# Inverse row transform of a Fourier layer: eight TensorE tiles of 64 rows by 32 columns in place of four of 128 by 32

## What was changed

The images of a quad are laid in the two halves of the partitions (`V` rows 0 to 39 and 64 to 103), so that a product contracts over 64 rows and streams 64 columns. A step now has 64 products (8 channels, 4 column groups, 2 row groups) and fills a pair of banks; there are 16 steps, and both VectorE and ScalarE evict one bank of each. The third `channels` product moves from before the transform into `finish`. `out_pair`, a new helper, numbers the banks of `finish` by octet.

```diff
-        Y_RING, F2_RING, S_RING, Z_RING = (2, 3, 6, 7), (4, 5, 1, 7), (0, 2, 3, 6), (2, 3)
+        Y_RING, F2_RING, S_RING, Z_RING = (2, 3, 6, 7), (4, 5, 1, 7), (0, 2, 3, 6), (2, 0)
         OUT_PAIRS = (4, 6, 0)
+        def out_pair(n):
+            return OUT_PAIRS[n % 8 % 3]
...
-        def z_step(n):
-            qd, k = divmod(n, 8)
-            dst = Z[0:VR, :].rearrange("p (h r o) -> p h r o", h=HW, r=J)[:, :, qd % 2::2]
-            return dst[:, :, :, 4 * k:4 * k + 4], bank(Z_RING[n % 2])[0:VR, :].rearrange("p (o r h) -> p h r o", o=4, r=2)
+        def z_step(n, r):
+            qd, k = divmod(n, 4)
+            dst = Z.rearrange("p (h r o) -> p h r o", h=HW, r=J)[:, :, 2 * r + qd % 2, 8 * k:8 * k + 8]
+            return dst, bank(Z_RING[n % 2] + r).rearrange("p (o h) -> p h o", o=8)
...
-                eng.dma_start(V[qd][KR * kr:KR * kr + KR, c0:c0 + MODES * CH], src).then_inc(v_loaded[qd], 16)
+                eng.dma_start(V[qd][64 * r:64 * r + KR, c0:c0 + MODES * CH], src).then_inc(v_loaded[qd], 16)
...
-                def back_over_h(qd, steps=range(8)):
+                def back_over_h(qd, steps=range(4)):
                     pe.wait_ge(v_loaded[qd], 64 * (l + 1))
                     for k in steps:
-                        n = 8 * qd + k
+                        n = 4 * qd + k
                         if n >= 2:
-                            pe.wait_ge(z_act if n % 2 else z_dve, l * 16 + n // 2)
-                        for c in range(4):
+                            pe.wait_ge(z_dve, l * 16 + n - 1)
+                            pe.wait_ge(z_act, l * 16 + n - 1)
+                        for c in range(8):
                             for part in range(4):
-                                c0 = part // 2 * MODES * CH + (4 * k + c) * MODES
-                                m = mm(bank(Z_RING[n % 2])[32 * part:32 * part + 32, 128 * c:128 * c + 128],
-                                       V[qd][:, c0:c0 + 32], back_h[:, 128 * part:128 * part + 128], start=True, stop=True)
+                                i, rr = divmod(part, 2)
+                                c0 = i * MODES * CH + (8 * k + c) * MODES
+                                for r in range(2):
+                                    rows = slice(64 * r, 64 * r + 64)
+                                    m = mm(bank(Z_RING[n % 2] + (r ^ i))[32 * part:32 * part + 32, 64 * c:64 * c + 64],
+                                           V[qd][rows, c0:c0 + 32], back_h[rows, 64 * rr:64 * rr + 64], start=True, stop=True)
                         m.then_inc(z_ps, 1)
...
-                        if 2 <= k < 7:
-                            pe.wait_ge(x_ready, l * 32 + 24 + 2 * n - 2)
+                        if 1 <= k < 7:
+                            if k >= 2:
+                                pe.wait_ge(x_ready, l * 32 + 24 + 2 * n - 2)
                             channels(n + 1)
...
                 channels(1)
-                channels(2)
                 back_over_h(0)
                 back_over_h(1)
-                back_over_h(2, range(2))
+                back_over_h(2, range(1))
                 finish(0)
                 pe.wait_ge(x_ready, l * 32 + 24 + 14)
                 channels(8)
-                channels(9)
-                back_over_h(2, range(2, 8))
+                back_over_h(2, range(1, 4))
                 back_over_h(3)
                 pe.wait_ge(x_ready, l * 32 + 24 + 16)
-                channels(10)
+                channels(9)
                 finish(1)
```

More of the change, by code:

```diff
@@ L52, in dft_tables @@
     back_h = np.zeros((128, 2, HW))
-    rows = back_h[:2 * KR].reshape(2, 4, 2, 5, 2, HW)
     back_w = np.zeros((128, 2, HW))
@@ L58, in dft_tables @@
         h6[i, :, 1, 0, :, i], h6[i, :, 1, 1, :, i] = sin, cos
-        rows[0, :, i, :, i], rows[1, :, i, :, i] = cos.T.reshape(4, 5, HW), -sin.T.reshape(4, 5, HW)
+        rows = back_h[64 * i:64 * i + KR].reshape(4, 2, 5, 2, HW)
+        rows[:, 0, :, 0], rows[:, 1, :, 0] = cos.T.reshape(4, 5, HW), -sin.T.reshape(4, 5, HW)
+        rows[:, 0, :, 1], rows[:, 1, :, 1] = sin.T.reshape(4, 5, HW), cos.T.reshape(4, 5, HW)
         back_w[64 * i:64 * i + MODES, i], back_w[64 * i + 32:64 * i + 32 + MODES, i] = (twice * cos.T)[W_MODES], (-twice * sin.T)[W_MODES]
@@ L63, in dft_tables @@
             over_w[i, :, odd, 0, :, i // 2, i % 2], over_w[i, :, odd, 1, :, i // 2, i % 2] = cos[:32, odd::2], -sin[:32, odd::2]
[L64 to L67, removed]
     return {"t_over_w": over_w.reshape(128, J * KR), "t_over_h": over_h.reshape(128, 4 * KR),
-            "t_back_h": np.concatenate([real, imag, crossed(real), crossed(imag)], axis=1),
+            "t_back_h": back_h.reshape(128, 128),
             "t_back_w": back_w.reshape(128, 128),
@@ L95, in take @@
             return arena[:, top[0] - n:top[0]]
-        over_w, over_h, back_h, back_w = take(J * KR), take(4 * KR), take(512), take(128)
+        over_w, over_h, back_h, back_w = take(J * KR), take(4 * KR), take(128), take(128)
         cwb = take(129)
@@ L197, in build @@
         WARM = (3, 1, 11, 3, 1, 4, 1, 1)
-        FC1_PAIRS, FC2_BANK = (6, 0, 4), 2
+        FC1_PAIRS, FC2_BANK = (0, 4, 6), 2
         def fc_block(n):
@@ L299, in s_part @@
             return s[:, a * 640:a * 640 + 640].rearrange("p (o y) -> p o y", o=CH)[:, :, 8 * tt:min(8 * tt + 8, MODES)]
-        def z_step(n):
-            qd, k = divmod(n, 8)
-            dst = Z[0:VR, :].rearrange("p (h r o) -> p h r o", h=HW, r=J)[:, :, qd % 2::2]
-            return dst[:, :, :, 4 * k:4 * k + 4], bank(Z_RING[n % 2])[0:VR, :].rearrange("p (o r h) -> p h r o", o=4, r=2)
+        def z_step(n, r):
+            qd, k = divmod(n, 4)
+            dst = Z.rearrange("p (h r o) -> p h r o", h=HW, r=J)[:, :, 2 * r + qd % 2, 8 * k:8 * k + 8]
+            return dst, bank(Z_RING[n % 2] + r).rearrange("p (o h) -> p h o", o=8)
         def load_v(eng, qd, i):
-            for kr in range(2):
-                p0 = 8 * kr + 4 * (qd // 2) + 2 * i + qd % 2
+            for r in range(2):
+                p0 = 8 * r + 4 * (qd // 2) + 2 * i + qd % 2
                 src = S[p0:p0 + 113:16, :].rearrange("p (a f) -> p a f", a=5)
                 c0 = i * MODES * CH
-                eng.dma_start(V[qd][KR * kr:KR * kr + KR, c0:c0 + MODES * CH], src).then_inc(v_loaded[qd], 16)
+                eng.dma_start(V[qd][64 * r:64 * r + KR, c0:c0 + MODES * CH], src).then_inc(v_loaded[qd], 16)
         tail_w = W_ALL[:, 0:TAIL_WORDS]
@@ L918, in channels @@
                             rows, cols = (slice(64 * b, 64 * b + 64) for b in (a, a ^ i))
-                            m = mm(bank8(OUT_PAIRS[n % 3] + i)[cols], cw[rows, rows], xcols(n, i)[rows],
+                            m = mm(bank8(out_pair(n) + i)[cols], cw[rows, rows], xcols(n, i)[rows],
                                    start=True, stop=False)
@@ L939, in finish @@
                                     q, cols = slice(64 * i, 64 * i + 64), slice(64 * a, 64 * a + 64)
-                                    m = mm(bank(OUT_PAIRS[n % 3] + i)[cols, 64 * h:64 * h + 64],
+                                    m = mm(bank(out_pair(n) + i)[cols, 64 * h:64 * h + 64],
                                            Z[q, z0 + 64 * a:z0 + 64 * a + 64], back_w[q, q], start=False, stop=h == 7)
@@ L1033, in _ @@
                     if n % 8 == 0:
-                        for m in range(2 * n + 1, 2 * n + 16, 2):
-                            act.wait_ge(z_ps, l * 32 + m + 1)
-                            dst, src = z_step(m)
+                        for m in range(n, n + 8):
+                            act.wait_ge(z_ps, l * 16 + m + 1)
+                            dst, src = z_step(m, 1)
                             nc.scalar.activation(dst, src, ACT.Identity).then_inc(z_act, 1)
                     act.wait_ge(o_ps, l * 32 + 2 * n + 2)
-                    b = OUT_PAIRS[n % 3]
+                    b = out_pair(n)
                     dst = x[:, 1024 * n:1024 * n + 1024].rearrange("p (h i w) -> p h i w", i=2, w=HW)
@@ L1133, in _ @@
                         dst = Xt[0:M, tt * 1280:(tt + 1) * 1280].rearrange("p (x k r i) -> p r x k i",
-                                                                           x=MODES, k=4, r=2)
+                                                                           x=MODES, k=2, r=2)
                         for ri in range(2):
@@ L1147, in _ @@
                 dve.wait_ge(a_spread, l * 6 + 6)
[L1148 to L1154, removed]
+                for n in range(16):
+                    if n == 8:
+                        dve.wait_ge(o_ps, l * 32 + 16)
+                    dve.wait_ge(z_ps, l * 16 + n + 1)
+                    dst, src = z_step(n, 0)
+                    nc.vector.tensor_copy(dst, src).then_inc(z_dve, 1)
                 if l + 1 < LAYERS:
```

## The computation

```python
def _spectral_conv(x, w):                       # M1 = M2 = 20
    x_ft = jnp.fft.rfft2(x, norm='ortho')
    out = jnp.einsum('bixy,ioxy->boxy', x_ft[:, :, :M1, :M2], w.astype(x_ft.dtype))
    out_ft = jnp.zeros((B, w.shape[1], H, W // 2 + 1), dtype=x_ft.dtype)
    out_ft = out_ft.at[:, :, :M1, :M2].set(out)
    return jnp.fft.irfft2(out_ft, s=(H, W), norm='ortho')
...
for sw, cw, cb in ((sw0, cw0, cb0), (sw1, cw1, cb1), (sw2, cw2, cb2), (sw3, cw3, cb3)):
    x1 = _spectral_conv(x, sw)
    x2 = jnp.einsum('bchw,oc->bohw', x, cw) + cb[None, :, None, None]
    x = _gelu(x1 + x2)
```

## Where the time went without the edit

| what | number |
|---|---|
| time, median of 3 runs | 664.07 us (661.41 to 670.96) |
| profiled execution: its own time / span of its slowest core | 664.72 us / 662.9 us |
| TensorE matmul busy, share of the span | 559.9 us, 84% |
| VectorE, ScalarE, GpSimd busy | 41%, 40%, 38% |
| chain that ended last: L910, L940, L873, L919 | 20%, 9%, 8%, 7% of the span |
| eviction of a step of L910 on VectorE (L1154), on ScalarE (L1038) | 692 ns, 598 ns |
| one `channels` product (L919, 8 matmul records) on the chain | 1.09 us |
| granted TensorE clock, mean of the core | 0.93 |
| instructions / DMA queue of instructions | 28,505 / 106 packets, 1.74 MB |

### One profiled run, no edit

How to read it: one execution, slowest core, us unless ns; L and a number is a source line. 1 busy time by engine, 2 the same in 40 slices (tenths; PEclk the granted TensorE clock), 3 DMA queues, 4 the chain that set the end, 5 groups by cost and what they waited for, 6 DMA issues and landing times.

```text
span 662.9 us, 28505 instructions; the slowest of 8 cores (651.2 to 662.9 us)
## 1 busy us (share of the span) xinstructions
PE 559.9 (84%) x13517; PEld 422.4 (64%) x13517; DVE 270.3 (41%) x431; ACT 265.7 (40%) x402; POOL 251.1 (38%) x141
## 2 busy tenths in 40 slices
PE   5378596989889798999887999888889999987994
PEld 2137594867679587768876777888577742233563
DVE  4279854303284520237362023637211100068547
ACT  0366320253572124448211434731134467742542
POOL 2286824345580624657060665626000000035001
PEclk8597799899999979999898999989899999978987
DMA  3500002310000131000014100000510000000000
GB/s 90 148 21 2 18 31 64 100 44 4 5 7 3 47 116 45 4 4 8 3 27 137 44 4 4 9 3 23 161 62 5 4 3 0 1 0 1 0 1 16
DMA packets 7353, 21.04 MB, mean 32 GB/s; under 512 B 1028, under 2 KB 2436, under 8 KB 7076
## 3 DMA queue, kind: packets, MB, share of 16 engines
q1 hardware_dynamic: 6788, 18.39, 9.1%
q10 hardware_dynamic: 384, 0.82, 0.5%
q0 software_dynamic: 64, 0.00, 0.1%
HBM read 12.40 MB, written 0.26 MB: 19 GB/s over the span
## 4 chain that ended last, share of the span: by engine, by line
PE 63%; DVE 11%; POOL 8%; issue 6%; DMA 6%; ACT 2%; SPq 2%; ACTq 0%; DVEq 0%; POOLq 0%
PE ps L910 20%; PE ps L940 9%; PE ps L873 8%; PE ps L919 7%; POOL modes L279 6%; PE ps L982 5%; PE ps L853 4%; DMA arena<-x 3%; DMA modes<-modes 3%; PE ps L968 2%; PE ps L896 2%; DVE arena L1078 2%; DVE modes L279 2%; ACT arena L1043 2%; PE ps L371 1%
## 5 line engine op out<-in xcount | busy, mean ns | idle before, releaser
L279 POOL TENSOR_TENSOR modes<-arena 128x1024 f32<-128x1024 f32 x56 | 133.1, 2412 | 81.2 <-ACT arena L1043 43.9
L910 PE MATMUL ps<-arena,modes 128*32 128x128 f32 x4096 | 130.2, 284 | 14.7 <-DMA modes<-modes 13.0
L910 PEld LDWEIGHTS ps<-arena,modes 128*32 128x32 f32 x4096 | 114.5, 114 | 35.0 <-DMA modes<-modes 16.5
L1154 DVE COPY arena<-ps 128x512 f32<-128x512 f32 x64 | 44.3, 692 | 180.3 <-PE ps L910 110.4
L853 PE MATMUL ps<-arena 128*64 128x80 f32 x2048 | 82.0, 245 | 26.9 <-DVE arena L1078 26.5
L853 PEld LDWEIGHTS ps<-arena 128*64 128x64 f32 x2048 | 79.1, 148 | 31.1 <-DVE arena L1078 21.6
L940 PEld LDWEIGHTS ps<-arena 64*64 64x64 f32 x4096 | 76.5, 135 | 33.6 <-issue 32.5
L1043 ACT ACTIVATE arena<-ps,arena 128x1024 f32<-128x1024 f32 x64 | 70.4, 1115 | 62.3 <-PE ps L940 62.3
L1078 DVE STREAM_TRANSPOSE arena<-modes 128x1024 f32<-128x1024 f32 x64 | 75.1, 1219 | 49.7 <-ACT arena L1043 38.2
L1038 ACT ACTIVATE arena<-ps 128x512 f32<-128x512 f32 x64 | 38.3, 598 | 135.4 <-PE ps L910 135.4
L940 PE MATMUL ps<-arena 64*64 64x64 f32 x4096 | 78.0, 219 | 9.9 <-issue 9.7
(11 more groups left out here) (139 smaller groups left out, 479.7 us busy)
## 6 DMA issues: line engine op xcount, KB each, us to landing
modes<-modes SPq DMA_DIRECT2D x56, 100.0 KB
arena<-sw SPq DMA_DIRECT2D x8, 640.0 KB, 4.7
arena<-x SPq DMA_DIRECT2D x5, 512.0 KB
arena<-tail_w SPq DMA_DIRECT2D x1, 1804.5 KB, 9.9
modes<-sw SPq DMA_DIRECT2D x4, 320.0 KB, 3.9
modes<-modes ACTq DMA_DIRECT2D x8, 100.0 KB
arena<-cwb SPq DMA_DIRECT2D x4, 64.5 KB, 1.9
arena<-x SPq DMA_DIRECT2D x1, 256.0 KB, 23.0
```

Source lines behind the costliest of these rows:

```text
L279: ops.tensor_tensor(halves[e % 6].rearrange("p (h w) -> p h w", w=32), src[:, 0], src[:, 1], ALU.subtract if odd else ALU.add).then_inc(do ...
L910: m = mm(bank(Z_RING[n % 2])[32 * part:32 * part + 32, 128 * c:128 * c + 128], V[qd][:, c0:c0 + 32], back_h[:, 128 * part:128 * part + 128 ...
L1154: nc.vector.tensor_copy(dst, src).then_inc(z_dve, 1)
```

## A guess before measuring

The prediction took instruction packets feeding TensorE in the inverse row transform as the bound: 9 to 26 us more a layer, plus about 1.1 us for the channels product, some 14 us a layer, 56 us in all, giving 720 us, range 662 to 775.

## Timing with the edit

The edit cost 16.7% of the run time.

The changed kernel takes 779.47 us (771.16 to 786.34, 4 runs) against 667.17 us: 1.167 times as long, 95% interval 1.148 to 1.186 (the 786.34 us run fell in the chip's slower state, and the ratio is of the others). The profiled execution took 777.47 us, with a span of 775.7 us.

A forecast was written before the change was run, and what follows sets the result against it.

The forecast's parts named there:

- the stops in the column transform of the kernel before: TensorE stops for "issue" after exactly 128 pairs, 2.84 us of work then 0.89 us of nothing; read as code arriving per packet.
- at about 2.8 us a packet: Inverse row transform: 16 instruction packets a layer at 2.6 to 3.7 us each; with the channels product, some 14 us more a layer.
- The third channels product: Formerly done while TensorE waited for the V loads, it moves onto the path: about 1.1 us a layer.
- The buffered code of about 2 us: Row transform: code already buffered takes about 2 us off the 42 to 59 us of packets a layer.
- The other side: Code comes several packets ahead, all eight tiles run together: 15 us less a layer, about 608 us; faster by over 2%: 0.15.
- the 0.95 us assumed: Row transform: a step of about 0.95 us would consume 128 pairs of weight load and matmul.

## Review

### Why the prediction was right in direction and too small

**The main cause: instructions arrive too slowly for records this short.** The change halves the columns of a product and doubles the products, so the row transform needs 2,048 matmul records a layer in place of 1,024, each with a weight load. The code came in packets of 128 records, about 3.8 us apart, and TensorE stood still until the next was there: 116.5 us of idle time for "issue" in a kernel that became 112 us slower. Those 116.5 us are 60 stops, and each ended 1.2 to 1.6 us after an instruction packet had landed. With the old tiles and only the records doubled the kernel took 778.91 us, with 100.4 us of the loss in the row transform; with the new tiles, as many columns and the records halved again (half of the channels left out) it took 658.67 us, against 667.25 us for the kernel before on that chip.

**What was right.** The prediction read the stops in the column transform of the kernel before, after exactly 128 records and with no semaphore behind them, as code that had not arrived, and forecast that the row transform would meet them. The reading holds: the 13 such stops over 0.3 us there ended 1.3 to 1.5 us after an instruction packet had landed. The row transform did meet them, 128 records at a time, and the instruction packets rose by 32, which for 8,232 more instructions is one per 257.

**The step that failed: "at about 2.8 us a packet".** The prediction gave 2.6 to 3.7 us and took 2.8 as likeliest, on the supposition that a packet comes sooner when the work on the last is shorter. Measured, the transform took 243.0 us for 4 times 16 packets, 3.80 us each. Between 1.56 and 2.08 us of work had no say in it: bursts of either length were followed by the next at the same distance, 3.56 to 3.85 us in one layer. The DMA records show why: a packet started to move 1.0 us or more after a burst had begun, took about 1.1 us, and was followed by the next burst about 1.4 us after it landed. Its start followed the beginning of the burst and not the end, so work that ended sooner brought it no sooner. The kernel before already had a spacing of 3.73 us with only 2.84 us of work in it, which should have been the likeliest value. So a layer's transform took 60.8 us where about 43 were forecast, against 33.0 us in the kernel before (30.5 by the prediction): it grew by 27.8 us and not by 12. Over four layers the difference is some 62 us; the gap between 720 and 779 us is 59. During the V loads single packets came later still: in the first layer two bursts began 6.47 us apart, with the DMA engines 44 to 57% busy, which the prediction had left out; the packet between them started 4.07 us after the first burst and then took 0.88 us.

**The smaller terms.** The third channels product was priced at 1.1 us a layer. Outside the row transform the span grew by 1.6 us in all (112.8 less 111.2), where 4.4 were forecast; but TensorE's stops for code in the column transform fell at the same time from 9.7 to 5.4 us, and its records rose from 78.0 to 84.2 us, so what the product itself cost is not shown. The buffered code of about 2 us was about right: after the wait for the V loads the first stop came after 148 to 216 records, which fits the rest of a packet and one whole packet.

**What the prediction did not see, and what cost little.** The mean granted clock fell from 0.93 to 0.81, as bursts of 1.5 us with stops of 2 us went by; work in a burst then took 2.08 us in place of 1.56. But with the old tiles and doubled records the clock stayed at 0.93 and the kernel was as slow; and in the third layer the spacing was the same at either clock, so the slower work went into the stop. At most about 11 us are left for the clock and the tiles in the transform, 243.0 us against 232.3 us with the old tiles.

**The other side.** The prediction put the time without the stops at 608 us. With the new tiles, as many columns and a quarter of the records (three channels of four left out) the kernel took 605.43 us: the streaming gain is real. For the change as written that figure was too hopeful. At a clock of 1.00, with code at hand, its records started 10.0 to 10.6 ns apart on average within a burst, so 128 of them are 1.28 to 1.36 us and not the 0.95 us assumed. An estimate from that is some 21 us for a layer's 16 steps, unstopped, and not 15.

Not settled is what fills the parts of a spacing of about 3.6 us in which the packet does not move: 1.0 us or more before it starts and about 1.4 us after it has landed. The DMA engines hold it for about 1.1 us (1.2% of 16 times 775.7 us, over 138 packets). That only one packet is fetched ahead, when the one before is begun, fits the first stops, the constant spacing and the start of each packet just after a burst's, but was not tried by itself. The Trainium skill ("Runtime: NRT & Kernel Launch", Instruction fetch mechanics) describes such a refill in blocks of 256 instructions and says "The cost of crossing a 16 KiB boundary is one DMA tail-bump, mostly hidden". The block size agrees with the 128 pairs between stops; "mostly hidden" does not hold here, where the crossings cost 116.5 us.

### What to carry to other kernels

Before cutting products smaller, count the instructions: here 128 pairs of weight load and matmul had to carry about 3.8 us of work, or TensorE waited for code. Look in the profile for "issue" stops after a constant number of records; their spacing, and not something that shrinks with the work between them, is the price of the next packet. If smaller tiles are wanted, lengthen the moving side so that the number of records falls as the array's use rises, as 256 columns did here (in a kernel that left out three channels of four).

### What the runs showed of the hardware

- The spacing of code packets hardly depends on what their instructions do: in the third layer they were 3.47 to 4.02 us apart for bursts of 2.02 us at a clock of 1.00, 3.56 to 3.85 us for bursts of 1.56 to 2.08 us, and 4.24 to 4.28 us for bursts of 2.34 and 3.48 us (eight tiles, 128 columns). Over the whole row transform of the changed kernel the spacing ran from 3.31 to 6.89 us.
- A packet of 16,384 bytes started to move 1.0 us or more after the burst before had begun, took 0.9 to 1.4 us, and TensorE went on 1.2 to 1.6 us after it had landed (60 stops of the changed kernel's row transform). In the longest spacings, with loads of data keeping the DMA engines 42 to 56% busy, it was the start that came later, up to 4.5 us after the burst's.
- Eight tiles of 64 by 32 stream side by side. A step of 16 products with 256 columns took 0.99 us on them; a step of 16 products with 128 columns took 0.95 us on four tiles of 128 by 32. The Trainium skill ("TensorE: Matmul & The Clock Gate", Why this matters for your kernels) says that row and column tiling compose, and these rows agree.
- At 64 columns the eight tiles are not held by streaming alone: at a clock of 1.00 a record started 10.0 to 10.6 ns after the last, on average over bursts of 1.47 to 1.56 us. On four tiles of 64 by 64, in the column transform of the kernel before, a record of 64 columns started 14.2 ns after the last (64 records in a row); twice as many tiles streaming freely would have halved that to 7.1 ns.
- In the third layer the granted clock fell from 1.00 to 0.50 (2.4 to 1.2 GHz) after bursts of 1.56 us with stops of 1.9 to 2.3 us, on eight tiles; it stayed at 1.00 through bursts of 2.02 us with stops of 0.5 to 2.0 us, on four.
